# Second walk of a graph kernel: steps of two columns of edges in place of four

**Profiler page.** One profiled execution on the slowest core, in us unless ns is written; L12 is line 12 of the kernel. 1 busy time (PEld: TensorE's weight loads), 2 busy tenths in 40 slices (PEclk: granted clock), 3 DMA queues, 4 the chain that ended last, 5 costly groups with the idle time before them and its releaser, 6 DMA issues.

```text
span 2210.0 us, 42541 instructions
## 1 busy us (share of the span) xinstructions
PE 1935.4 (88%) x9408; PEld 1475.5 (67%) x9408; DVE 1712.2 (77%) x3000; ACT 909.8 (41%) x3071; POOL 1613.0 (73%) x1763
## 2 busy tenths in 40 slices
PE   4699989789999989999977998888988988777997
PEld 3567766567777766777746886666666766665886
DVE  5499989899999968888867996677857877444676
ACT  1100000246666644444446884476815776000123
POOL 6777777777777776777656777777777777777772
PEclk8899999899999999999988999999999999999998
DMA  5355555444444455667645333333333333333335
GB/s 148 110 167 167 176 160 174 120 139 143 144 143 148 139 158 175 193 187 218 196 150 167 106 106 105 104 106 106 106 103 106 106 106 105 104 106 105 106 105 161
DMA packets 134043, 302.47 MB, mean 137 GB/s; under 512 B 31152, under 2 KB 67530, under 8 KB 133664
## 3 DMA queue, kind: packets, MB, share of 16 engines
q0 software_dynamic: 79872, 218.21, 34.1%
q10 hardware_dynamic: 43508, 71.27, 9.3%
q1 hardware_dynamic: 10444, 10.38, 1.6%
HBM read 267.74 MB, written 38.40 MB: 139 GB/s over the span
## 4 chain that ended last, share of the span: by engine, by line
POOL 29%; PE 28%; issue 18%; DVE 14%; DVEq 5%; DMA 3%; ACT 2%; POOLq 0%; SPq 0%; ACTq 0%
POOL rows L581 29%; PE ps L1721 16%; PE ps L1917 3%; DVE sums L886 3%; DMA rows<-gdram,ids 2%; PE ps L1937 2%; PE ps L1919 1%; DVEq L791 1%; DVEq L806 1%; DVE sums L949 1%; DVE onehot L784 1%; DVEq L803 1%; PE ps L1867 1%; PE ps L1785 1%; DVE sums L813 1%
## 5 line engine op out<-in xcount | busy, mean ns | idle before, releaser
L1721 PE MATMUL ps<-rows,onehot 128*128 x5632 | 1348.8, 393 | 154.7 <-SPq L437 91.4
L1721 PEld LDWEIGHTS ps<-rows,onehot 128*128 128x128 f32 x5632 | 1063.2, 193 | 378.1 <-issue 209.6
L581 POOL DMA_INDIRECT rows<-gdram,ids x832 | 788.7, 948 | 281.3 <-issue 229.7
L581 POOL DMA_INDIRECT rows<-in_x_dram,ids x832 | 797.7, 959 | 267.2 <-issue 238.8
L869 DVE TENSOR_TENSOR sums<-sums,ps 128x256 f32 x400 | 167.7, 419 | 300.4 <-PE ps L1721 282.7
L840 DVE SCALAR_TENSOR_TENSOR onehot<-tkey,node_p,ps 128x512 f32<-128x512 f32 x403 | 298.6, 741 | 9.7 <-issue 5.2
L886 DVE TENSOR_TENSOR sums<-ps,sums 128x800 f16<-128x800 f32 (+1 forms) x156 | 215.5, 1415 | 1.6 <-issue 1.6
L784 DVE SCALAR_TENSOR_TENSOR onehot<-tkey,node_p,ps 128x1024 f32<-128x1024 f32 x152 | 193.3, 1272 | 2.2 <-DVE steps_i L763 1.0
L1461 ACT ACTIVATE wT<-wT,a 128x208 f16<-128x208 f16 x312 | 116.1, 454 | 175.3 <-DVE wT L778 175.3
L1406 ACT COPY sums<-ps 128x256 f32<-128x256 f32 x49 | 18.2, 372 | 345.1 <-PE ps L1777 345.1
L1461 ACT ACTIVATE onehot<-bias,a 128x208 f16<-128x208 f16 x312 | 116.1, 454 | 66.8 <-DVE bias L778 61.6
(11 more groups left out here) (289 smaller groups left out, 2030.3 us busy)
## 6 DMA issues: line engine op xcount, KB each, us to landing
xpd<-sums ACTq DMA_DIRECT2D x48, 384.0 KB, 3.3
sums<-xpd ACTq DMA_DIRECT2D x48, 384.0 KB
rows<-in_x_dram,ids POOLq DMA_INDIRECT x832, 2.8
rows<-gdram,ids POOLq DMA_INDIRECT x832, 2.7
xt<-in_x_dram ACTq DMA_DIRECT2D x96, 128.0 KB, 2.3
gdram<-in_x_dram ACTq DMA_DIRECT2D x5, 1250.0 KB
gdram<-sums ACTq DMA_DIRECT2D x48, 128.0 KB
out_dram<-sums SPq DMA_DIRECT2D x5, 896.0 KB
```

Source lines behind the costliest of these rows:

```text
L581: pool.indirect_dma_start(rows[:, at:at + D], None, source, bass.IndirectOffsetOnAxis(ap=lists(n, p)[:, s * h + k:s * h + k + 1], axis=0)) ...
L1721: prod = M.matmul(ps[:, h, 0:width], onehot[:, u % U, k, :], rows[:, bass.ds(at + k * stride, width)], start=(k == 0), stop=(k == q - 1))
```

**Timings so far.**

| what | before |
|---|---|
| median of 3 runs | 2209.81 us (2207.0 to 2212.33) |
| profiled execution, its own time | 2212.0 us |
| its span | 2210.0 us |
| PE / DVE / ACT / POOL busy | 88% / 77% / 41% / 73% |
| both walks' matmuls (L1721) | 5632, 1348.8 us |
| one-hots of 512 elements a partition (L840) | 403, mean 741 ns |
| one-hots of 1024 elements a partition (L784) | 152, mean 1272 ns |
| evictions of 256 elements (L869) | 400, mean 419 ns |
| step 52 of the last chunk starts on TensorE | 2053.1 us |
| product with W (L1937), first and last start | 2056.9, 2199.4 us |
| sum of a tile (L1142), first and last start | 2057.9, 2200.1 us |
| DMA from 1426 us to 2050 us | 105 GB/s throughout |

**Computes.**

```python
def gnn(h, rel, w_ih, w_hh, b_ih, b_hh, src, dst, etype):
    red = segment_sum(h[src] + rel[etype], dst)
    return gru_cell(red, h, w_ih, w_hh, b_ih, b_hh)

def gcn(x, W, row, col):                 # row, col: src, dst and 6,250 more loops
    deg = segment_sum(ones, row)
    h = x @ W.T
    return segment_sum((rsqrt(deg)[row] * rsqrt(deg)[col])[:, None] * h[col], row)

x = layernorm(x + gnn(x, ..., src, dst, edge_type_16))
out = layernorm(x + gcn(x, L1_gnn_W, src, dst))
```

**Modification.** Groups of the walk have 2 columns (H1), so 104 + 48 = 152 steps a chunk; gather groups and ring keep 4 (HR). The arrival of a gather group counts for two groups, and a slot is free after the second of them. The batches come in every fourth step. The plan of the steps, which no longer fits one bank at once, is made in three parts in place of two, with one more step until the releases.

```diff
 CH = 4
 G = C // CH
-H1 = 4
+H1 = 2
+HR = 4
 S1 = 4
 RING1 = 8
 NG1 = G // H1
+NGR = G // HR
 J1 = NG1 + NT - 1
 SUB = 16
...
-                sp.sem_inc(s_grp[n], 1)
+                sp.sem_inc(s_grp[n], 1 + n)
...
-            first_groups(1, RING1, H1)
-            groups(1, free1_i, CH * NG1, RING1, H1, CH * J1)
+            first_groups(1, RING1, HR)
+            groups(1, free1_i, CH * NGR, RING1, HR, CH * J1)
...
                 with pool.Fori(0, turns // 4) as i:
                     for p in range(4):
-                        issue(1, gdram[:, :], S1, H1, D, s_tix, i * 4 + (a + p), (a + p) % 4, base=half(a + p))
-                issue(1, gdram[:, :], S1, H1, D, s_tix, a + turns - 1, (a + turns - 1) % 4, False, half(a + turns - 1))
+                        issue(1, gdram[:, :], S1, HR, D, s_tix, i * 4 + (a + p), (a + p) % 4, base=half(a + p))
+                issue(1, gdram[:, :], S1, HR, D, s_tix, a + turns - 1, (a + turns - 1) % 4, False, half(a + turns - 1))
...
                 def node_hots(j, h, word):
-                    tiles = ((word & (D - 1)) * H1).with_bounds(min_val=0, max_val=C - H1)
+                    tiles = ((word & (D - 1)) * H1 + min(j // J1, CH - 1) * G).with_bounds(min_val=0, max_val=C - H1)
                     V.scalar_tensor_tensor(
...
+            def planned_nodes(g, chunks, k):
+
+                part = slice(g * J1, (g + chunks) * J1)
+                note(V.tensor_copy(node_t1[:, part], slot1(k, chunks)))
+                note(V.tensor_scalar(node_p1[:, part], slot1(k, chunks), float(P), None, ALU.mult))
+
+            def planned_groups(g, k):
+
+                part = slice(g * J1, (g + 1) * J1)
+                step(V.tensor_tensor(grp1[:, part], slot1(k), iota[:, 0:J1], ALU.add))
+                step(V.tensor_scalar(grp1[:, part], grp1[:, part], float(NG1 - 1), None, ALU.min))
+                note(V.tensor_scalar(steps1[:, part, 0], grp1[32:33, part], float(g * NG1 + 1), None, ALU.add))
+                note(V.tensor_scalar(past1[0:NG1, g, :], grp1[0:NG1, part], iota_p[0:NG1, 0:1], None, ALU.is_le))
+
+            def plan_first():
 
                 dve.wait_ge(s_plan_mm, 2)
-                note(V.tensor_copy(node_t1, ps[:, 7, 0:CH * J1]))
-                note(V.tensor_scalar(node_p1[:, 0:CH * J1], ps[:, 7, 0:CH * J1], float(P), None, ALU.mult))
+                planned_nodes(0, 3, 0)
                 settle()
                 dve.sem_inc(s_node_rd, 1)
 
-            def plan_groups():
+            def plan_second():
...
+                    last = ps[64:65, 7, g * NG1:(g + 1) * NG1].rearrange("p (r s) -> p r s", s=2)[:, :, 1]
+                    note(V.tensor_scalar(free1_i[:, g * NGR:(g + 1) * NGR], last, float(g * J1), None, ALU.add))
...
-                    walk_second(at, at + 3 * U, permute_in(1, 0, perm1, 3, U))
+                    walk_second(at, at + 4 * U, permute_in(1, 0, perm1, 4, U))
                     dve.wait_ge(s_own[1], OWN_B * 16)
-                    walk_second(at + 3 * U, at + THIRDS * 3 * U, permute_in(1, U, perm1, 3, U))
+                    walk_second(at + 4 * U, at + THIRDS * 4 * U, permute_in(1, U, perm1, 4, U))
                 else:
-                    walk_second(at, at + THIRDS * 3 * U, permute_in(g + 1, 0, perm1, 3, U))
-                at += THIRDS * 3 * U
-                walk_second(at, at + U, permute_in(g + 1, THIRDS * U, perm1, 2, 2))
+                    walk_second(at, at + THIRDS * 4 * U, permute_in(g + 1, 0, perm1, 4, U))
+                at += THIRDS * 4 * U
+                walk_second(at, at + 2 * U, permute_in(g + 1, THIRDS * U, perm1, 4, 2))
                 mark(g + 1)
-                walk_second(at + U, at + 2 * U)
+                walk_second(at + 2 * U, at + 4 * U)
                 extract(g + 1, scratch1)
-                walk_second(at + 2 * U, (g + 1) * J1)
+                walk_second(at + 4 * U, (g + 1) * J1)
...
-                q, stride, ring = ((H, RS, S), (H1, D, RING1))[n]
+                q, stride, ring = ((H, RS, S), (H1, D, RING1 * HR // H1))[n]
...
-                    k = i * 3 * U + u
-                    if k > 5 and k % 3 == 0:
-                        joint_batch(ahead + k // 3 - 2, perm1[k // 3 % 2])
+                    k = i * 4 * U + u
+                    if k > 7 and k % 4 == 0:
+                        joint_batch(ahead + k // 4 - 2, perm1[k // 4 % 2])
 
                 def rest(i, u):
-                    if u % 2 == 0:
-                        joint_batch(ahead + THIRDS * U + u // 2 - 2, perm1[u // 2 % 2])
-                    if u == 7:
+                    if u % 4 == 0:
+                        joint_batch(ahead + THIRDS * U + u // 4 - 2, perm1[u // 4 % 2])
+                    if u == 14:
                         marks(g + 1)
 
                 begin_chunk(g + 1)
-                walk_second(at, at + THIRDS * 3 * U, 3 * U, earlier)
-                at += THIRDS * 3 * U
-                walk_second(at, at + 2 * U, 2 * U, rest)
-                walk_second(at + 2 * U, (g + 1) * J1, (g + 1) * J1 - at - 2 * U)
+                walk_second(at, at + THIRDS * 4 * U, 4 * U, earlier)
+                at += THIRDS * 4 * U
+                walk_second(at, at + 4 * U, 4 * U, rest)
+                walk_second(at + 4 * U, (g + 1) * J1, (g + 1) * J1 - at - 4 * U)
```

More of the change, by code:

```diff
@@ L90 @@
 EPS = 1e-5
-assert NG1 + NT - 1 == J1 and PUTS[-1][0] + PUTS[-1][1] == ROOTS[-1] and S == S1 == U and NB - THIRDS * U == 2 and WIN + 3 * U + 4 * W8 == J and BATCHES + 2 == NB and WIN % U == 0 and (J1 - (3 * THIRDS + 2) * U) % (5 * U) == 0 and not any(t % U for t in ROOTS) and NT % 2 == 1 and NT % FG == 0 and NG % (2 * S) == 0 and NG1 // S1 % 4 == 1 and C % (2 * SC) == 0 and J % U == 0 and J1 % U == 0
-assert C * P >= E and C % (S * H) == 0 and RND % U == 0 and SUB % CH == 0 and NG1 % S1 == 0 and CH * NG1 % RING1 == 0 and RING1 * H1 <= S * H and RING1 * D * H1 <= S * H * RS and G % PB == 0
+assert NG1 + NT - 1 == J1 and PUTS[-1][0] + PUTS[-1][1] == ROOTS[-1] and S == S1 == U and NB - THIRDS * U == 2 and WIN + 3 * U + 4 * W8 == J and BATCHES + 2 == NB and WIN % U == 0 and J1 > 4 * U * (THIRDS + 1) and not any(t % U for t in ROOTS) and NT % 2 == 1 and NT % FG == 0 and NG % (2 * S) == 0 and NGR // S1 % 4 == 1 and HR == 2 * H1 and C % (2 * SC) == 0 and J % U == 0 and J1 % U == 0
+assert C * P >= E and C % (S * H) == 0 and RND % U == 0 and SUB % CH == 0 and NGR % S1 == 0 and CH * NGR % RING1 == 0 and RING1 * HR <= S * H and RING1 * D * HR <= S * H * RS and 3 * J1 <= 512 and CH == 4 and G % PB == 0
 assert WIN >= NG + U and B * SUB <= 1024 and FIRST + 2 * (NT - 1) + 1 < WIN
@@ L216, in build @@
         deg_half, deg_sq, deg_root = (planned(NT) for _ in range(3))
-        planned = again(begin_b, begin_b + SUB * P // 2)
+        planned = again(begin_b, begin_b + SUB * P * 3 // 4)
         node_t1 = planned(CH * J1)
@@ L273, in build @@
         steps1 = steps_v[1].rearrange("p (j w) -> p j w", w=2)
-        free_i, free1_i = steps_i[64:65, 0:P], steps_i[64:65, P:P + CH * NG1]
+        free_i, free1_i = steps_i[64:65, 0:P], steps_i[64:65, P:P + CH * NGR]
         need = steps_i[0:1, (J + 2) * 5:(J + 2) * 5 + 2]
@@ L293, in build @@
         xt = sb("xt", [P, 2, D])
-        at1 = [RING1 * H1 * D]
+        at1 = [RING1 * HR * D]
         def late(*shape, dt=F32):
@@ L316, in build @@
         joint = words16(flat[:, places + columns:places + 3 * columns], PB, 2 * G)
-        spare = [words16(onehot[:, u, H1:H, :].rearrange("p k v -> p (k v)")[:, 0:2 * G], 2, 2 * G) for u in range(U)]
+        spare = [words16(onehot[:, u, HR:H, :].rearrange("p k v -> p (k v)")[:, 0:2 * G], 2, 2 * G) for u in range(U)]
         perm1 = [(words16(flat[:, 0:places], PB, P), words16(flat[:, places:places + columns], PB, G),
@@ L321, in build @@
         scratch1 = late(2 * G)
-        at1[0] = RING1 * H1 * D
+        at1[0] = RING1 * HR * D
         st_all, mv_all = late(U, 6), late(U, 2)
@@ L384, in group_of, with slot1 @@
                 LAST_ROOTS[0][0] // U + k for k, (a, n) in enumerate(LAST_ROOTS) if a <= t < a + n)
+        def slot1(k, chunks=1):
+            return ps[:, 7, k * J1:(k + chunks) * J1]
         def weight_tiles():
@@ L499, in _ @@
                    allow_small_or_imprecise_dtypes=True).then_inc(s_const, 1)
-            Q.iota(iota_p[:, :], pattern=[[NG1, CH]], base=0, channel_multiplier=1,
+            Q.iota(iota_p[:, :], pattern=[[P, CH]], base=0, channel_multiplier=1,
                    allow_small_or_imprecise_dtypes=True).then_inc(s_const, 1)
@@ L559, in lists @@
             def lists(n, p):
-                return ids[:, p, :] if n == 0 else ids[:, p // 2, p % 2 * S1 * H1:(p % 2 + 1) * S1 * H1]
+                return ids[:, p, :] if n == 0 else ids[:, p // 2, p % 2 * S1 * HR:(p % 2 + 1) * S1 * HR]
             def stage(n, width, known, i, p):
@@ L594, in _ @@
             pool.wait_ge(s_ids[0], C // (S * H) + 1)
-            turns = NG1 // S1
+            turns = NGR // S1
             def half(p):
@@ L602, in _ @@
```

(65 more changed lines are left out.)

**Estimate beforehand.** Gathers, not matmuls, bound the second walk, at 1.25 us a column. First tile's sum at 2103, plus 104 us of steps, three root stages of 4, 3 and 10 us: 2232, less 4 of slots: 2228 us, 8 in 10 between 2210 and 2245.

**Outcome.** New time over old: 1.013, so slower.

| | before | after |
|---|---|---|
| median of 6 runs | 2209.77 us (2207.0 to 2212.33) | 2238.71 us (2234.63 to 2241.2) |
| ratio to before, 95% interval | | 1.013 (1.0117 to 1.0143) |
| profiled execution, its own time | 2212.0 us | 2237.98 us |
| its span | 2210.0 us | 2236.1 us |

A forecast was written before the change was run, and what follows sets the result against it.

The forecast's parts named there:

- The sign: Whole kernel: slower by over 0.2% with chance 0.83, within 0.2% 0.09, faster by over 0.2% 0.08.
- the main cause: Last chunk: its final 48 steps begin at step 104 of 152, at 2099 us in place of 2053, 46 us later.
- the term for the slot waits: Second walk's gathers: of the 35 us in which they waited for a free slot, 4 us come back.
- the pace of the last steps: After the first tile's sum: VectorE sets 46 steps at 2.27 us, 2.54 less 0.27 for half the one-hot; 104 us.
- some 165 us of work off TensorE: 384 of 1,600 columns, two matmuls of about 0.22 us each, mostly beside the gathers, where TensorE has slack.
- The strongest way to the other side: Last steps: VectorE's idle is waiting for TensorE, steps fall to 1.95 us, 12 us of slot waits return: 2206 us; faster 0.08.
- The forecast kept the clock out of the last steps: Last steps: TensorE's clock does not enter their time; no size given.
- the rest: After the last tiles: 10 us to the end.

The follow-up runs named there:

- with the words kept: Changed kernel with the words of three steps carried in registers across the four seams between sections of the last 48 steps: 2230.61 us, ratio 1.0087.

**Why the prediction was right, and which steps of it missed.**

The forecast was 2228 us, 2210 to 2245, slower with a chance of 0.83. Measured: 2238.71 us. The sign and the main cause held; the term for the slot waits had the wrong sign, and the pace of the last steps was near the measured one by errors that cancelled.

**Main cause: the last chunk's end, 17 of 26 us.** The forecast said that the gathers, at 1.25 us a column, are left as they are, and that the final 48 steps, which carry the second stage, start later, since they begin at step 104 of 152 and not at 52 of 100. So it was. The first tile's sum moved from 2057.9 to 2109.8 us, 42.5 us of it beyond the gathers' own delay (forecast 45), and the 49 sums then took 116.3 us in place of 142.2 (forecast 119). Five kernels with the same code but a step size for each chunk separate the two losses: with only the last chunk in steps of two columns the span was 17.5 us above the one with all chunks in fours; with only the last chunk in fours 8.5 us; all in twos 26.4 us. From the last gather to the end it took 51 to 53 us in the changed kernel and the three of these with the last chunk in twos, and 33 to 35 us before and in the two with it in fours.

The forecast took some 165 us of work off TensorE; its busy time fell by 59 us and bought nothing outside that stretch: with chunks 1 to 3 in steps of two the gathers took 1073.0 us from first to last, as before (1073.1). The trace's 0.95 us for a gather is not its transfer; before, rows landed 2.7 us after issue. The Trainium skill, Perfetto Trace Analysis, section Per-instruction lifecycle, says that the profiled end of such a DMA is the end of descriptor generation, not of the movement; the trace agrees, with 946 ns and 2.7 us.

**The step that failed: "I give back 4 us of the slot waits".** They rose by 9. From 1090 to 1300 us GpSimd waited 29.7 us for a free slot before and 38.5 us after, and the last gather came at 2184.8 and not 2175.4 us. With chunk 0 alone in fours the waits were 29.3 us again, and the gathers took 1073.0 us from first to last, against 1073.1 before and 1082.0 after. The forecast had only TensorE's lighter work to rest this term on, and did not look at the steps where these waits lie. When the second walk opens, the ring is full and GpSimd stands still until columns are worked off, so what counts there is columns per microsecond of the steps. Busy times of both kernels just after the opening (window; its length, PE, PEld, DVE, ACT, POOL busy, granted clock, DMA share, GB/s), before:

```profile
1160.00:1180.00 20.00, 12.70 (x48) 9.82 (x46) 16.14 (x36) 10.50 (x27) 11.44 (x13) 0.83 0.44 129
...
1220.00:1240.00 20.00, 20.00 (x99) 16.09 (x98) 18.21 (x25) 17.55 (x48) 15.26 (x18) 1.00 0.36 107
```

and after:

```profile
1160.00:1180.00 20.00, 9.61 (x23) 5.97 (x24) 13.28 (x38) 7.51 (x19) 7.57 (x8) 0.61 0.30 92
...
1220.00:1240.00 20.00, 17.52 (x75) 10.61 (x73) 18.37 (x32) 17.91 (x51) 15.26 (x18) 1.00 0.35 107
```

From 1220 us on TensorE fills its time before, and after it doesn't, while VectorE is as busy as before with thinner steps. Three steps and a batch took 6.57 us before (1204.33 to 1210.90 us), that is 3 x 208/100 = 6.2 columns; four steps and a batch took 6.54 us after (1208.20 to 1214.74 us), 4 x 208/152 = 5.5 columns. Up to 1189 us VectorE had made 10 evictions before and 11 after, some 21 and 15 columns. That chunk 0 holds the gathers is shown. How the 9 us divide between VectorE's rate, the length of a step's chain and TensorE's clock was not tried (from 1160 to 1180 us the granted clock was 0.61 after and 0.83 before, means of its two levels, 1.2 and 2.4 GHz).

**Right by luck: 2.27 us a step in the last 46.** The forecast read 2.54 us off the last two evictions, took it for VectorE's own pace in all of these steps, and took half a one-hot, 0.27 us, off. Neither holds. The second of those two evictions stood behind a single load of a word to a register in VectorE's queue, which took 0.91 us where others take 0.30:

```profile
L835 DVEq TENSOR_LOAD <-steps_i x1: 906/906/906, 2194.8 to 2194.8; - x1
```

The last 48 steps run in sections, and just behind a seam between two of them the queue loads a second word. Such steps took 2.55 to 2.57 us before and after, where nothing else came between: halving the one-hot took off nothing, as the idle before the eviction grew from 0.68 to 0.95 us. After the first tile's sum ten evictions of the changed kernel stood behind a second load and three more behind one load of 0.91 to 0.93 us. The others came mostly 1.92 to 2.28 us apart, and together with the slow ones they average 2.2 us. With the second load kept off the seams, the steps behind the first of them took 1.95 us each and the 49 sums 110.7 us in place of 116.3. So VectorE's queue held the slow steps, and the price is a load there, not a mean over all. What holds the other steps is not shown. From 2120 to 2143 us the profile's chain of waits goes through VectorE and its queue, but TensorE, with 1.95 us of work a step, was busy 22.77 of these 23 us (columns as above):

```profile
2120.00:2143.00 23.00, 22.77 (x114) 19.14 (x114) 19.03 (x62) 4.10 (x11) 17.79 (x21) 1.00 0.36 107
```

**The strongest way to the other side**, steps at TensorE's 1.95 us and 12 us of slot waits back, for 2206 us, came true in neither part as a whole. Between the seams steps did take about that long; in all 46 steps it would have been worth about 12 us. The slot waits went the other way. The forecast kept the clock out of the last steps, and no step is shown to have been held by it: it was 0.50 from 2189 to 2195 us, but the one long step there, 3.89 us, is accounted for by two loads of 0.98 and 0.95 us.

Sum, forecast and measured: first tile's sum 2099 (with the 4 us taken off) and 2109.8 us; the 49 sums 119 and 116.3; the rest 10 and 10.0. That is a miss of 8 us in the span: the slot term, 13 us in all, less 3 us by which the sums began earlier against the last gather and 3 us in the sums. The sum ends at the end of the span, and the time of the execution is 2 us more (2237.98 against 2236.1 us), which it left out.

**What to carry to other kernels.**

Where gathers set the pace, as here, matmuls taken away return nothing; look at what changes place behind the last gather. When steps are a fixed walk over groups plus tiles, and the tail of that walk carries other work, a finer group moves the tail's start towards the end: compute that start in gathered columns before anything else, and choose the step size chunk by chunk, coarse where the tail or a full ring waits. A buffer that is full when a stage opens is emptied in columns per step, not by the stage's average. And before one step's length is multiplied by 46, look at several, with what the queue did in each.

**What the runs showed of the hardware.**

- A word loaded to a register in VectorE's queue costs 0.30 us for the load, 0.19 us for the arithmetic on it and 0.02 us for its bound, 0.5 us in all. In the last steps of the changed kernel it shows as "issue" idle before the eviction, 0.95 us with two loads and 0.33 us with one.
- The same load took 0.91 to 1.05 us at times near the end, in the kernel before, after and with the words kept, while the output stores moved some 340 GB/s. The rate alone is not the cause, which stays open: from 1182 to 1193 us the DMA moved 352 GB/s in the changed kernel and the loads took 0.30 us:

```profile
L841 DVEq TENSOR_LOAD <-steps_i x6: 299/302/307, 1182.9 to 1192.7; - x6
```

- One-hots of 1024, 512 and 256 elements took 1272, 741 and 474 ns: 531 ns for 512 elements more, 267 for 256 more, so about 207 ns that don't shrink with the size. The Trainium skill, Perfetto Trace Analysis, section Optimizing Scalar/DVE Operations, names an overhead per VectorE instruction, larger when it reads PSUM (these do), and says that larger operations can help where the engine is saturated; the trace agrees in kind, and with thinner steps this part and the 420 ns eviction were paid 208 times more.
- Taking 768 of 5632 matmuls away took 70 us off the busy time of that line, not 768 x 0.216 = 166; the mean of one rose from 393 to 405 ns. Why is not shown.
